# Writing out the loop over the rounds of a two-stream transformer kernel

## The edit

The two loops (`sp.Fori` of the DMA queue's program and `eng.Fori` of the four compute engines) become Python loops. The same instructions are issued in the same order, seven times over instead of once inside a loop, and each `k` is now a number, so that the values in the waits and the address of the x and out transfers are constants.

```diff
@@ -302,7 +302,7 @@
                 sp.wait_ge(fin_ready[s], fin_ready.at(k, 0))
                 sp.dma_start(out_v[b], fin[s][:, :, :]).then_inc(s_st[s], 16)
 
-            with sp.Fori(0, ROUNDS - 1) as k:
+            for k in range(ROUNDS - 1):
                 for s in range(STREAMS):
                     sp.wait_ge(xfree[s], xfree.at(k, 0))
                     sp.dma_start(xin[s][:, :, :], x_v[(k + 1) * STREAMS + s]).then_inc(s_ld[s], 16)
@@ -1098,7 +1098,7 @@
             first_turns += s
     first = parts(0, 0)
     interleave(first_turns, chain(head(*first), tail(*first)), head(*parts(1, 0)))
-    with eng.Fori(1, rounds) as k:
+    for k in range(1, rounds):
         mine = parts(0, k)
         interleave(turns, chain(head(*mine), tail(*mine)), chain(tail(*parts(1, k - 1)), head(*parts(1, k))))
     for _ in tail(*parts(1, rounds - 1)):
```

## The computation

```python
def _L0_attn_ref(x, norm_g, Wq, Wkv, Wout, out_norm_g):
    xn = layer_norm(x, norm_g)
    q = xn @ Wq
    kv = xn @ Wkv
    ...
    sim = jnp.einsum('bhid,bjd->bhij', q, k)
    attn = jax.nn.softmax(sim.astype(jnp.float32), axis=-1).astype(sim.dtype)
    out = jnp.einsum('bhij,bjd->bhid', attn, v)
    ...
    out = out @ Wout
    return layer_norm(out, out_norm_g)

def _layer(x, wqkv, qs, ksc, wo, lg, lb, w1, b1, w2, b2):
    h = shift_token(x)
    qkv = h @ wqkv
    ...
    q = l2norm(q) * qs
    k = l2norm(k) * ksc
    q, k = rotary_xpos(q, k)
    o = local_attention(q, k, v)
    ...
    x = x + o @ wo
    h = shift_token(x)
    ...
    h = h @ w1 + b1
    a, g = jnp.split(h, 2, axis=-1)
    h = a * jax.nn.gelu(g, approximate=False)
    x = x + h @ w2 + b2
    return x

x = L0_attn_x
x = x + _layernorm(_L0_attn_ref(_layernorm(x, axis=-1), ...), axis=-1)
x = x + _layernorm(_L0_ffn_ref(_layernorm(x, axis=-1), ...), axis=-1)
```

## Baseline

| | before |
|---|---|
| time, median of 3 runs (lowest to highest) | 1493.67 us (1493.19 to 1495.45) |
| span of the profiled execution | 1491.3 us |
| instructions in the profile | 24524 |
| TensorE matmul (PE) busy | 1321.9 us, 89% |
| TensorE weight load (PEld) busy | 1098.5 us, 74% |
| VectorE (DVE) busy | 974.3 us, 65% |
| ScalarE (ACT) busy | 800.1 us, 54% |
| GpSimd (POOL) busy | 367.0 us, 25% |
| mean granted TensorE clock | 0.980 of full speed |
| instruction transfers (q8 and q14) | 1.36 MB and 0.34 MB |

### Profiler output for the unedited kernel

The page is one execution under the profiler, slowest core; times in us unless marked ns, Lnnn a source line. Parts: engine busy times, 40 slices in busy tenths (PEclk is TensorE's granted clock), DMA queues, the critical chain, the costliest instruction groups (busy, mean ns, idle before and its releaser), DMA issues.

```text
span 1491.3 us, 24524 instructions
## 1 busy us (share of the span) xinstructions
PE 1321.9 (89%) x8600; PEld 1098.5 (74%) x8600; DVE 974.3 (65%) x2524; ACT 800.1 (54%) x2146; POOL 367.0 (25%) x213
## 2 busy tenths in 40 slices
PE   3989889899898998989989998999989999799996
PEld 2877778777677776877867777777777777687776
DVE  2387755867467764677656776477754777548774
ACT  1456644566346663566535665446644566445663
POOL 3133212322122222222222222222312222113220
PEclk9999999999999999999999999899999999999998
DMA  4000000000000000000000000000000000000000
GB/s 132 4 5 1 1 5 8 5 1 1 9 5 5 1 1 9 4 5 1 1 9 5 4 1 6 5 8 1 1 6 8 4 1 1 5 5 1 1 1 7
DMA packets 15342, 10.56 MB, mean 7 GB/s; under 512 B 3397, under 2 KB 14321, under 8 KB 15217
## 3 DMA queue, kind: packets, MB, share of 16 engines
q1 hardware_dynamic: 15217, 8.86, 2.0%
HBM read 6.76 MB, written 2.10 MB: 6 GB/s over the span
## 4 chain that ended last, share of the span: by engine, by line
PE 29%; issue 28%; DVE 24%; POOL 11%; ACT 6%; SPq 1%; POOLq 0%; DVEq 0%; ACTq 0%
POOL rn L355 6%; PE ps L930 4%; DVE t L665 4%; DVE t L666 4%; PE ps L860 4%; DVE qk L647 3%; PE ps L894 3%; PE ps L1016 3%; DVE ss L670 3%; PE ps L809 3%; POOL rn L344 3%; PE ps L873 2%; POOL rstd L335 2%; PE ps L826 2%; PE ps L1026 2%
## 5 line engine op out<-in xcount | busy, mean ns | idle before, releaser
L355 POOL TENSOR_TENSOR rn<-ss,halfpow 128x16 f32<-128x16 f32 x64 | 236.4, 3693 | 560.8 <-DVE ss L672 560.8
L480 ACT ACTIVATE pb<-ps,nmax 128x192 f32<-128x192 f32 (+1 forms) x512 | 196.4, 391 | 142.7 <-DVE nmax L700 124.4
L960 PE MATMUL ps<-v,pT 128*128 128x64 f32 x1536 | 200.6, 267 | 0.0
L960 PEld LDWEIGHTS ps<-v,pT 128*128 128x128 f32 x1536 | 195.9, 192 | 1.0
L335 POOL TENSOR_TENSOR rstd<-arg,halfpow 128x2 f32<-128x2 f32 x96 | 66.8, 696 | 471.5 <-DVE arg L557 366.7
L894 PE MATMUL ps<-wqkv_s,shT 128*128 128x512 f32 x384 | 179.2, 603 | 3.7 <-ACT shT L434 3.7
L930 PE MATMUL ps<-kT,qT 128*128 128x192 f32 (+1 forms) x1024 | 180.6, 301 | 0.0
L930 PEld LDWEIGHTS ps<-kT,qT 128*128 128x128 f32 x1024 | 154.6, 192 | 3.2
L700 DVE TENSOR_REDUCE nmax<-ps 128x2 f32<-128x256 f32 (+1 forms) x256 | 123.8, 487 | 50.4 <-PE ps L930 44.1
L947 PE MATMUL ps<-ident,pb 128*128 128x128 f32 x768 | 129.8, 278 | 9.7 <-DVE pT L729 3.8
L860 PE MATMUL ps<-qT,kT 128*128 128x256 f32 x512 | 132.8, 386 | 5.1 <-ACT kT L417 5.1
(11 more groups left out here) (106 smaller groups left out, 2296.8 us busy)
## 6 DMA issues: line engine op xcount, KB each, us to landing
xin<-in_L_attn_x_dram SPq DMA_DIRECT2D x16, 128.0 KB, 2.1
out_dram<-fin SPq DMA_DIRECT2D x16, 128.0 KB, 1.8
wqkv_s<-in_L_ffn_wqkv_dram SPq DMA_DIRECT2D x1, 1536.0 KB
sq<-in_L_ffn_w_dram SPq DMA_DIRECT2D x1, 682.0 KB
wo_s<-in_L_ffn_wo_dram SPq DMA_DIRECT2D x1, 512.0 KB
sq<-in_mask_dram SPq DMA_DIRECT2D x1, 256.0 KB
rot<-in_rot_dram SPq DMA_DIRECT2D x1, 256.0 KB
wq_s<-in_L_attn_Wq_dram SPq DMA_DIRECT2D x1, 256.0 KB
```

What stands on the lines that cost most here:

```text
L355: pool.tensor_tensor(rn[s][:, t, :], ss[s][:, t, :], halfpow[:, 0:2 * HEADS], ALU.pow).then_inc(rn_ready[s], 1)
L480: ins = act.activation(pb[s][2 * t + u % 2][:, e, keys(t)], B4[:, u % 2, :].rearrange("p (e n) -> p e n", e=2)[:, e, keys(t)], ACT.Exp, bi ...
L960: ins = pe.matmul(B4[:, 3, hd * DH:(hd + 1) * DH], pT[s][u % 2][:, e, b, :], v8[s][:, b, hd * DH:(hd + 1) * DH], start=(b == 0), stop=(b = ...
```

## Measured

New time over old: 0.9899, so faster.

| | before | after |
|---|---|---|
| time, median | 1493.49 us (1493.19 to 1495.45) | 1478.52 us (1475.48 to 1482.33) |
| span of the profiled execution | 1491.3 us | 1478.2 us |
| instructions in the profile | 24524 | 23248 |
| TensorE busy | 1321.9 us | 1321.5 us |
| mean granted TensorE clock, profiled execution | 0.980 | 0.981 |

The changed kernel takes 0.9899 of the time before, with a 95% interval of 0.988 to 0.9918: 15.0 us less. In a second measurement it took 1477.90 us beside 1493.30 us, the same ratio (0.9887 to 0.9912). The forecast was 1479.7 us.

A forecast was written before the change was run, and what follows sets the result against it. TensorE, busy for 89% of the span, was taken to bound the steady rounds. Six jumps of 2.33 us, 14.0 us, off 1493.67 us gave 1479.7 us, 8 times in 10 between 1475 and 1485 us.

The forecast's parts named there:

- Constants alone: In the waits of each round, constants in place of register values should bring 0 us.
- A jump: At the loop edge, from L738 to L834, 5.44 us with a jump against 3.11 us without: 2.33 us.
- Six jumps, 14.0 us, 1479.7 us: Seven passes have six jumps back; 6 x 2.33 = 14.0 us off 1493.67 us gives 1479.7 us.
- All of this: VectorE's and TensorE's issue pauses at the edge, 2.23 and 2.7 us each, all lie on the path, uncovered by queued work.
- GpSimd's and ScalarE's jumps: At the loop edge these engines jump too but have idle time there, so nothing is added for them.
- The rival: Seven further straight rounds outrun instruction transfers: two jump-size pauses per round add 32.6 us, 1512 us; chance of slower 0.02.

The follow-up runs named there:

- the repeat: The changed kernel measured once more with nothing altered, beside the kernel before: 1477.90 us, ratio 0.9899.

## Review

### Why the prediction was right

The kernel became 15.0 us faster because the jumps back at the end of the loop are gone, above all VectorE's. With the loop put back on VectorE alone the kernel took 1492.97 us, where the kernel before took 1493.23 us.

- **Constants alone were to bring 0 us.** Right. With rounds written out but every wait still computed from a register by the same register instructions, the kernel took 1476.27 us, as fast as with constants. The prediction had read this from the first round, which always had constants and ran through its projections no faster than the next.
- **A jump was to cost 2.33 us between VectorE's residual sum and TensorE's next transposes.** Right. The stretch took 5.43 to 5.65 us at the six jumps before and takes 3.11 or 3.12 us at all edges after. The edge at which the loop was entered without a jump had shown 3.11 us in the kernel before.
- **Six jumps, 14.0 us, 1479.7 us.** The seven rounds became 13.7 us shorter in the profiled executions. By medians it is 15.0 and, measured again, 15.4 us. The remainder of about 1 us was not forecast. It goes together with a higher clock, which is not shown to be its cause: the mean granted clock was 0.976 to 0.980 in the 13 executions of the kernel before beside the repeat, and 0.981 to 0.986 in all nine of the changed kernel.
- **All of this was said to lie on the path.** Right for VectorE's pause and too broad for TensorE's. With the loop on TensorE alone, TensorE paused 15.8 us in all before the first matmul of a round, yet the kernel took only 1481.46 us. The 3.1 us norm chain of VectorE and GpSimd covers most of TensorE's pause. The sum was not harmed, since it was taken from the stretch over both engines and didn't add up pauses of each.
- **The clock was in no term of the prediction.** The changed kernel's times scatter over 1475.48 to 1482.33 us while the first four of the kernel before kept within 3 us. In the first 20 us from an edge the clock was 0.83 of full speed at six of seven edges in the kernel before and 0.74 at one. In the changed kernel it was 0.91 at five and 0.83 at two. Stretches of 2.5 us inside these windows show the lower level of 1.2 GHz (0.50). With the jump TensorE was idle for 2.4 to 3.1 us before its first matmul and 1.6 to 2.5 us before its transposes; without it, for 0.8 and 1.8 us. After the change, the rounds with a mean clock of 0.99 took 178.34 to 179.66 us and those with 0.98 took 179.54 to 180.70 us. In the round of 180.70 us the clock was down a second time, to 0.91, in the 20 us ahead of its end. The run with the highest mean clock (0.986) was the fastest, 1475.48 us. The clock doesn't settle all of it: rounds that began alike, with 0.91, took 178.34 and 179.66 us.
- **GpSimd's and ScalarE's jumps were to be covered by idle time.** Right: with the loop on these two and on the DMA queue's engine the kernel took 1477.63 us.
- **The rival was straight code that outruns the instruction transfers.** It didn't happen. No pause for "issue" is left at any edge, and the instruction transfers moved 1.49 MB in place of 1.70 MB. Written-out code was not more to bring in, because TensorE's and VectorE's loop bodies were brought in again on each pass: with TensorE's loop put back alone the transfers of 16 KB rose from 69 to 83, and with VectorE's those of 8 KB from 44 to 58.

Why a jump costs so much is answered in part. A compare-and-branch takes about 108 ns by the Trainium skill ("Advanced Engine Details and Errata", section "Control Flow Timing"). By an estimate from that figure six jumps would have been worth 0.6 us, and a reader who priced them so would have forecast no change. The measurement decides for the long loop: 2.33 us each. Where the target is near, the runs agree with a small price: jumps over a loop of two instructions at the same places left the kernel at 1478.48 us. The difference is in fetching the target, as the hint shows. The same long loop with a prefetch hint for its closing branch took 1477.07 us, with no pause left. In the kernel before, an instruction transfer of 0.36 to 0.55 us lies inside each of VectorE's six pauses; with the hint no such transfer of 8 KB is in the trace behind any edge for 5 us. The transfer is not the whole pause, and what fills the some 1.4 us behind it stays open.

The same page of the Trainium skill, in its section "ISA Cache", says that an engine keeps instructions in lines of 16 KB, 256 instructions each, and only two of them (it gives more room on TensorE). The profile before agrees with the size for TensorE's instructions, 1.36 MB in 83 transfers, or 16.4 KB each; on the queue that brings VectorE's, ScalarE's or GpSimd's it shows half of it, 0.34 MB in 42. TensorE's and VectorE's loops of a whole round didn't stay in such a store, as the 14 more transfers of each show. With ScalarE's and GpSimd's loops put back the 8 KB transfers fell from 44 to 28, so these were brought in less often than straight code. The loop with hints had 78 and 11 transfers, which isn't explained. How the store works beyond that was not tried.

### What to carry to other kernels

Look at the edge of a loop in the timeline. A pause for "issue" in front of the first instruction of a pass was the price of a jump here. It counted on the engine whose next steps the others wait for (VectorE), not on the busiest one (TensorE). If such a pause lies on the chain, try a prefetch hint on the closing branch: here one argument of the loop brought 16.2 us, as much as writing the loop out, and kept the code short. After that the dependent chain at the edge is worth more attention than registers in waits: moving one set of statistics ahead of it brought another 15.4 us.

### What the runs showed of the hardware

- A jump back over a whole round cost VectorE 2.2 to 2.5 us and TensorE 2.4 to 3.1 us of pause. A jump over two instructions, or a far one with a prefetch hint, cost no pause that the timeline shows.
- TensorE's branch shows the price in its own record: 3.29 to 3.95 us for a far jump, 0.34 to 0.39 us for one with a hint, 0.08 us where the loop ended. VectorE's record is 0.06 to 0.09 us in each case, and its price lies behind it, 2.8 to 3.0 us until the first instruction of the pass, or 0.2 to 0.3 us with the hint.
- The price depends on where the target lies. Moving VectorE's loop head near a block's end (slot 236) made its pause 3.04 to 3.35 us instead of 2.22 to 2.44 us and the kernel 4.3 us slower. In a loop over two rounds a second pause of 1.51 to 1.54 us a few instructions behind the target went away when the heads of TensorE's and VectorE's loops were put at a block's start (1485.76 us to 1482.38 us).
- A shorter idle time of TensorE at the edge went with a shorter time at the lower clock behind it, at five of seven edges. Rounds that are alike in code then differed by up to 2.4 us (178.34 and 180.70 us). What decides in which rounds that happens was not tried.
